# Routing phase of an MoE tower: raw expert matrices sent early to the place of their low parts, low parts on VectorE

## The chip, the core and the metric

The kernel runs on one core of one Trainium2 chip. The metric is the device time of one execution in microseconds. Before the change three runs took 632.74 us in the median (632.23 to 634.42). All rows below come from one execution that the hardware profiler recorded. Engines are named TensorE (PE, its weight loads PEld), VectorE (DVE), ScalarE (ACT), GpSimd (POOL) and SyncE (SP, which issues DMAs). L1401 is line 1401 of the kernel before.

## The reference, cut to what matters

A state-space kernel produces h (8 x 256 tokens x 256 channels), a causal attention block is added, and then a mixture of experts:

```
x      = layernorm(h)
logits = x @ router_w + router_b              # 2048 tokens, 8 experts
probs  = softmax(logits); the top two are kept, their probabilities are the weights
shared = gelu(x @ sw1 + sb1) @ sw2 + sb2
expert_out[e] = gelu(x @ rw1[e] + rb1[e]) @ rw2[e] + rb2[e]
h = h + shared + sum over the two kept experts of prob * expert_out
```

Each of the 8 experts has two matrices, 256x512 and 512x256, 512 KB each in f32, and the shared one has two of the same size.

## The kernel before, in words

The program has four phases one after the other, each a block in which the five engines run their own lists of instructions and wait for each other by semaphores; at the end of a block all engines meet. The phases are the state-space part, attention, the shared expert with the routing (`shared_and_routing_phase`, 363.7 to 463.9 us of the span), and the routed experts (`expert_phase`).

Matrix products keep nearly f32 accuracy by splitting each operand into a high part (a cast to fp32r, on ScalarE) and a low part (the operand minus its high part), and adding three products: high by high, high by low, low by high. So every matrix has to be split before it is used. The sixteen expert matrices and the two shared ones are numbered 0 to 17 in `MATS`: 0 and 1 are the shared ones, 2 + 2e and 3 + 2e those of expert e. Numbers 2 to 15 are split in the routing phase. The places of expert 7 (`HELD`) hold the shared matrices during that phase, so 16 and 17 are only loaded in it, and split in the phase of the experts.

In the routing phase:

- SP brings a raw matrix into one of two rooms `wst0` and `wst1`, by turns, with one DMA each (L1264). ScalarE writes the high part into `w1_all` or `w2_all` (`weights_high`, L1332), VectorE or GpSimd the low part beside it (`weights_low`, L1401, or L1287). The next load into that room waits for the low part of the matrix before (L1261, L1263). `POOL_MATS` says whose low part GpSimd makes: matrices 2 to 7. `matrices_at(j)` says at which job of the main loop a matrix is split.
- The logits come first, in eight halves h of 256 tokens: TensorE turns two normalised tiles (`turn_half`), ScalarE takes the high part (`x_high_half`, L1313), VectorE the low part (`x_low_half`, L1384), TensorE multiplies (`logits`), ScalarE adds the router's bias (`logits_out`, L1320), TensorE turns the result back. Ahead of the first `logits_out` ScalarE waits for all eight small constants, of which it needs the bias alone.
- Then VectorE works through the routing: softmax, the two best experts (to `sel_b`, L1454), ranks by way of two matrix products (L1674), tile numbers, and one-hot rows (`row_oh`, L1513), a chain in which nearly every instruction waits for the one before. Beside it TensorE runs the shared expert in sixteen jobs j (four chunks n of 512 tokens, four columns c each): `first_layer(j)` (L1603), gelu and its high part on ScalarE (L1360, L1364), its low part on GpSimd for the first ten jobs (L1282) and on VectorE for the last six (L1540), `second_layer(j)` (L1617), `turn_back` (L1634) and an addition to h on VectorE (`add_to_h`, L1408).
- TensorE's list ties the two together. `first_layer(4)` needs the low part of the second chunk (`x_low(1)`, L1390), which stands in VectorE's list in the middle of the routing chain. At job 10 TensorE inverts the placement with 32 products (L1662) of the one-hot rows; it waits for `row_oh` and for `add_to_h(0)` on VectorE, whose bank it reuses.
- GpSimd, after its low parts, waits for the inverted placement, fetches the first two token tiles (L1292) and loads the experts' first biases into `shared_place` with one DMA of 2 MB (L1295). It waits for that DMA to land, and only then meets the others at the block's end.

Of the kernel before, what the change touches and what calls it, by code (L numbers as in the profile page):

```python
# [6 lines left out]
F32 = mybir.dt.float32  # L7
# [1102 lines left out]
NE = 8  # L1110
# [8 lines left out]
def shared_and_routing_phase(nc, h_all, x_dram, router_w, router_b, sw1, sw2, sb1_t, sb2_t, idn, tri_b,  # L1119
                             rank8, tile_no, lanes_h, pair_code, w1_all, w2_all, w1, w2, stats, fetch_i, place_i, w_top, step_code,  # L1120
                             shared_place, b1_all, wst, w_in, spare, xin, x_in):

# [8 lines left out]
    POOL_JOBS = 10  # L1131
    POOL_MATS = range(2, 8)
    PAIRS_ = 2 * TILES
    INVERT_AT = 10
    CHUNK_AT = (3, 0, 1, 2)
    with ExitStack() as ctx:
# [3 lines left out]
        def sem(name):  # L1140
            return ctx.enter_context(nc.semaphore(name))
# [51 lines left out]
        const_in = sem("ro_const_in")  # L1193
        rw_in_done = sem("ro_rw_in")
        w_hi_done = sem("ro_w_hi_done")
        w_lo_done = sem("ro_w_lo_done")
        w_lo_g = sem("ro_w_lo_g")
        prep = sem("ro_prep")
# [36 lines left out]
        def parts(m):  # L1235

            e, second, _ = MATS[m]
            w, k = (w2_all, FC) if second else (w1_all, KC)
            return wst[m % 2][:].rearrange("p (k n) -> p k n", k=k), w[:, e, :, 0], w[:, e, :, 1]

        def matrices_at(j):

            return {1: [2], 2: [3], 3: [4], 4: [5]}.get(j, [j] if j >= 6 else [])

        block = ctx.enter_context(nc.Block())

        @block.sync
        def _(sp):
            sp.dma_start(rw_in[:], router_w.rearrange("(k p) e -> p k e", p=P)).then_inc(rw_in_done, 16)
            for m, (_, _, src) in enumerate(MATS[:2]):  # L1250
                sp.dma_start(parts(m)[0], src.rearrange("(k p) n -> p k n", p=P)).then_inc(w_in[m % 2], 16)
            for dst, src in ((rb[:], router_b.unsqueeze(1)), (tri[:], tri_b), (rk[:], rank8.unsqueeze(0).to_broadcast([P, NE])),
                             (tno[:], tile_no.unsqueeze(0).to_broadcast([P, SLOT_TILES])),
                             (b1c[:], sb1_t), (b2c[:], sb2_t),
                             (lanes[:], lanes_h.unsqueeze(0).to_broadcast([P, P])), (code_in[:], pair_code)):
                sp.dma_start(dst, src).then_inc(const_in, 16)
            for m, (_, _, src) in enumerate(MATS):
                if m < 2:
                    continue
                if m - 2 in POOL_MATS:  # L1260
                    sp.wait_ge(w_lo_g, m - 3)  # L1261
                else:
                    sp.wait_ge(w_lo_done, m - 1 if m < 4 else m - 1 - len(POOL_MATS))  # L1263
                sp.dma_start(parts(m)[0], src.rearrange("(k p) n -> p k n", p=P)).then_inc(w_in[m % 2], 16)  # L1264

        @block.gpsimd
        def _(g):
# [10 lines left out]
            for j in range(POOL_JOBS):  # L1278
                g.wait_ge(ghi_a, j + 1)
                if j >= 3:  # L1280
                    g.wait_ge(y_acc, j - 2)
                g.tensor_tensor(g_lo[j % 3][:], gl[j % 2][:], g_hi[j % 3][:].bitcast(F32), ALU.subtract).then_inc(glo_g, 1)  # L1282
                for m in matrices_at(j):
                    if m in POOL_MATS:
                        raw, hi, lo = parts(m)
                        g.wait_ge(w_hi_done, m + 1)
                        g.tensor_tensor(lo, raw, hi.bitcast(F32), ALU.subtract).then_inc(w_lo_g, 1)  # L1287
            g.wait_ge(xt_ps, HALVES + CH - 1)
            g.wait_ge(x_out, 16 * CH)
# [18 lines left out]
        def _(act):  # L1308
# [20 lines left out]
            def weights_high(m):  # L1329
                raw, hi, _ = parts(m)  # L1330
                act.wait_ge(w_in[m % 2], 16 * (m // 2 + 1))
# [12 lines left out]
            logits_out(HALVES - 1)  # L1344
            act.wait_ge(sub_done, 1)
            act.activation(pr, pr, ACT.Exp).then_inc(exp_done, 1)
            for n in range(CH):
                for c in range(FC):
# [18 lines left out]
                    for m in matrices_at(j):  # L1367
                        weights_high(m)
            output(act, CH - 1)

        @block.vector
        def _(v):
# [50 lines left out]
            for h in range(HALVES):  # L1423
# [108 lines left out]
            for n in range(CH):  # L1532
                for c in range(FC):
# [18 lines left out]
        def _(pe):  # L1552
# [95 lines left out]
            for j in range(JOBS):  # L1648
# [32 lines left out]
def expert_phase(nc, x_dram, y_dram, fetch_i, place_i, shared_place, b2_all, idn, w1_all, w2_all, step_code,  # L1681
# [8 lines left out]
    with ExitStack() as ctx:  # L1690
# [221 lines left out]
        def _(act):  # L1912
# [8 lines left out]
            def step(i, par, k):  # L1921
# [9 lines left out]
                if isinstance(i, int) and 1 <= i <= 8:  # L1931
                    m, c = (i - 1) // 4, (i - 1) % 4
                    act.wait_ge(w_in[m], 16 * (NE + 1))
                    raw, hi, _ = quarter(m, c)
# [75 lines left out]
def tower_kernel(nc, x_t, a_real_t, a_imag_t, b_t, log_dt, w_qkv, b_qkv, w_o, b_o, router_w, router_b,  # L2010
# [7 lines left out]
    with ExitStack() as ctx:  # L2018
# [10 lines left out]
        with (nc.sbuf_tensor("w_hi", [P, KC, 4 * DM], F32R) as w_hi, nc.sbuf_tensor("w_lo", [P, KC, 4 * DM], F32R) as w_lo,  # L2029
              nc.psum_tensor("psum", [P, 8, 512], F32) as psum):  # L2030
            with nc.sbuf_tensor("w_in", [P, KC, 4 * DM], F32) as w_in:
# [3 lines left out]
                            h_all, stats)  # L2035
        shared_place = sb("shared_place", [P, TILES * DM])
        w1_all = sb("w1_all", [P, NE, KC, 2, FF], F32R)
        w2_all = sb("w2_all", [P, NE, FC, 2, DM], F32R)
# [6 lines left out]
                                 tri_b, rank8, tile_no, lanes_h, pair_code, w1_all, w2_all, w1, w2, stats,  # L2045
                                 fetch_i, place_i, w_top, step_code, shared_place, b1_all, wst, w_in, spare, xin, x_in)
        expert_phase(nc, x_dram, y_dram, fetch_i, place_i, shared_place, b2_all, idn, w1_all, w2_all, step_code,
# [60 lines left out]
```

## Time and profile before

| | |
|---|---|
| median of three runs | 632.74 us (632.23 to 634.42) |
| profiled execution | 636.85 us, its span 635.1 us |
| granted TensorE clock, mean | 0.903 |
| busy of the span | PE 79%, DVE 70%, ACT 40%, POOL 46% |
| routing phase, 363.7 to 463.9 us | PE 76.0 us busy, DVE 74.1, ACT 53.1, POOL 42.4 |

The busy times of the last row are of 100.2 us. No engine fills the routing phase; each of the gaps has to be looked up by what ended it. The rows of this document are read so: start and duration in us, engine, line, operation, output and inputs, shape, count, and in brackets the idle time of the engine ahead of it with what ended it.

### The profile page before, as it was taken

To read this page: it belongs to the slowest core of one execution; us is meant where nothing else is said; L and a number is where in the kernel's file an instruction comes from. 1 tells how busy PE (TensorE), PEld (TensorE's weight loads), DVE (VectorE), ACT (ScalarE), POOL (GpSimd) and SP (SyncE) were. 2 spreads that over 40 slices of the span, in tenths; PEclk is the share of its full clock that TensorE was granted. 3 is DMA by queue.
4 is the path that set the end of the run, shared out by engine and by line. 5 is a ranking of instruction groups with operands and counts; after the bars stand their busy time and mean duration, and the time that the engine had idled before them with its cause. 6 is when DMAs were issued, how large, how long until landed. Compare 5 with 4: busy or idle time off the path is not lost. (4 is left out here: it accounts for less than half of the span.)

```text
span 635.1 us, 12313 instructions
## 1 busy us (share of the span) xinstructions
PE 500.2 (79%) x4044; PEld 380.5 (60%) x4059; DVE 442.7 (70%) x857; ACT 254.8 (40%) x491; POOL 294.0 (46%) x297
## 2 busy tenths in 40 slices
PE   0524575378999999999998577698779899999946
PEld 0423464355667666766665354586558688888835
DVE  7899967773859595866845267997448576777735
ACT  1312243216272644536263246375525243444431
POOL 2399965726354353425351223595025355555420
PEclk9856776789999999999999969798869899999988
DMA  7200002111120202021120052325732122222229
GB/s 155 76 1 1 0 0 79 29 39 42 26 68 1 68 0 66 0 66 36 30 66 1 2 188 87 99 68 165 246 127 75 59 74 75 75 74 77 63 96 335
DMA packets 29502, 45.02 MB, mean 71 GB/s; under 512 B 4961, under 2 KB 21089, under 8 KB 28961
## 3 DMA queue, kind: packets, MB, share of 16 engines
q1 hardware_dynamic: 23536, 28.00, 16.0%
q0 software_dynamic: 4464, 14.42, 6.8%
q10 hardware_dynamic: 1472, 2.23, 1.1%
q8 instruction: 16, 0.26, 0.2%
q14 instruction: 14, 0.11, 0.1%
HBM read 26.94 MB, written 9.31 MB: 57 GB/s over the span
## 5 line engine op out<-in xcount | busy, mean ns | idle before, releaser
L804 DVE TENSOR_REDUCE at_cm<-psum 128x2 f32<-128x512 f32 (+1 forms) x96 | 60.4, 684 | 48.6 <-remote 47.6
L693 POOL TENSOR_SCALAR_AFFINE_SELECT at_pt<-at_pt 128x512 f32<-128x512 f32 x64 | 42.8, 680 | 59.4 <-ACT at_pt L728 57.2
L728 ACT ACTIVATE at_pt<-psum 128x512 f32<-128x512 f32 x96 | 55.9, 600 | 18.7 <-PE psum L1015 16.1
L1834 POOL DMA_INDIRECT y_scratch<-ex_y,place_i x39 | 38.4, 985 | 51.2 <-DVE ex_y L1987 51.2
L1877 PE MATMUL ex_ps<-w_all,ex_h_hi 128*128 x156 | 59.4, 414 | 0.4 <-issue 0.4
L676 POOL TENSOR_TENSOR at_m<-at_qk,at_rope 128x256 f32<-128x256 f32 x32 | 33.2, 1059 | 54.8 <-DVE at_qk L812 54.8
L472 PE MATMUL psum<-s_a_re,s_zc 128*32 128x64 f32 x512 | 25.3, 297 | 40.3 <-DVE s_a_re L337 24.2
L1828 POOL DMA_INDIRECT spare<-x_scratch,fetch_i x37 | 35.8, 968 | 44.0 <-PE ex_ps L1850 34.2
L1860 PE MATMUL ex_ps<-w_all,ex_x_hi 128*128 x156 | 52.2, 417 | 4.0 <-issue 3.2
L1925 ACT CAST ex_h_hi<-ex_ps 128x512 fp32r<-128x512 f32 x39 | 22.9, 587 | 76.4 <-PE ex_ps L1867 76.4
L1972 DVE TENSOR_TENSOR ex_hb<-ex_ps,shared_place 128x512 f32<-128x512 f32 x39 | 27.0, 692 | 32.1 <-PE ex_ps L1860 17.0
L1014 PE MATMUL psum<-at_qm,at_ka 128*128 128x512 f32 x96 | 45.7, 476 | 0.0
L1879 PE MATMUL ex_ps<-w_all,ex_h_lo 128*128 x156 | 43.8, 281 | 0.0
L472 PEld LDWEIGHTS psum<-s_a_re,s_zc 128*32 128x32 f32 x512 | 18.2, 161 | 42.3 <-issue 38.4
L1012 PE MATMUL psum<-at_cz,at_select_b 128*128 128x256 bf16 (+1 forms) x256 | 37.6, 249 | 4.3 <-ACT at_cz L746 4.3
L1015 PE MATMUL psum<-at_qm,at_kb 128*128 128x512 f32 x96 | 38.0, 395 | 0.0
L1860 PEld LDWEIGHTS ex_ps<-w_all,ex_x_hi 128*128 128x128 f32 x156 | 28.1, 198 | 10.2 <-issue 5.1
L1877 PEld LDWEIGHTS ex_ps<-w_all,ex_h_hi 128*128 128x128 f32 x156 | 29.3, 188 | 5.8 <-issue 0.7
L1860 PE MATMUL ex_ps<-w_all,ex_x_lo 128*128 x78 | 32.1, 411 | 0.0
L991 PE MATMUL psum<-at_km,at_qc 128*128 128x512 f32 x64 | 31.2, 545 | 0.6 <-DVE at_cm L804 0.6
L1012 PEld LDWEIGHTS psum<-at_cz,at_select_b 128*128 128x128 bf16 x256 | 15.8, 98 | 25.1 <-issue 23.2
L439 POOL TENSOR_TENSOR s_a_im<-s_c_im,s_p 128x2048 f32 x8 | 29.7, 3722 | 1.9 <-POOL s_p L432 1.5
(294 smaller groups left out, 1463.7 us busy)
## 6 DMA issues: line engine op xcount, KB each, us to landing
wst<-in_rw SPq DMA_DIRECT2D x16, 512.0 KB, 3.7
at_km<-at_ka SPq DMA_DIRECT2D x32, 128.0 KB, 2.6
at_qm<-at_qc SPq DMA_DIRECT2D x32, 128.0 KB, 2.6
x_scratch<-shared_place POOLq DMA_DIRECT2D x4, 512.0 KB, 3.6
shared_place<-in_b_all POOLq DMA_DIRECT2D x1, 2048.0 KB, 8.7
shared_place<-y_scratch SPq DMA_DIRECT2D x8, 256.0 KB, 7.9
out<-h_all SPq DMA_DIRECT2D x8, 256.0 KB, 4.3
s_c_re<-in_x_t SPq DMA_DIRECT2D x2, 512.0 KB, 7.2
```

The lines of the kernel that those rows point to most:

```text
L472: last = pe.matmul(ps[half][32 * j:32 * j + 32, 64 * q:64 * q + 64], zc[half][:, 4 * q + j, :], a[half][:, 4 * q + j].rearrange("p b l -> ...
L693: g.affine_select(out=d, in_=d, compare_op=ALU.is_ge, fill=0.0, base=0, pattern=[[0, 4], [1, P]], channel_multiplier=-1).then_inc(msk_g, 1)
L728: act.activation(pt[n % 2][:, c * 512:(c + 1) * 512], ps[:, SCORE + u % 4, :], ACT.Exp, scale=1.0 / math.sqrt(HS)).then_inc(ex_a, 1)
L804: v.tensor_reduce(dst, ps[:, SCORE + u % 4].rearrange("p (h k) -> p h k", h=4 if c == 0 else 2), AX_X, ALU.max).then_inc(mx_v, 1)
L1012: pe.matmul(out[:, i * width:(i + 1) * width], selb[:, 4 * n + j, :], cz[:, SEQ - width:SEQ], start=i == 0, stop=False, skip_group_check=True)
L1014: pe.matmul(out, ka[par][:, n, keys], x, start=False, stop=False, skip_group_check=True)
L1015: pe.matmul(out, kb[par][:, n, keys], x, start=False, stop=True, skip_group_check=True).then_inc(sc_ps, 1)
L1828: g.indirect_dma_start(out=xin[i % 2], out_offset=None, in_=x_dram, in_offset=bass.IndirectOffsetOnAxis(ap=fetch_i[:, i:i + 1], axis=0)).t ...
L1834: g.indirect_dma_start(out=y_dram, out_offset=bass.IndirectOffsetOnAxis(ap=place_i[:, i:i + 1], axis=0), in_=yo[i % 2][:], in_offset=None) ...
L1860: last = pe.matmul(ps[:, par, :], x, w, start=n == 0, stop=n == len(pairs) - 1)
L1877: pe.matmul(ps[:, 4 + par, :], h_hi[par][:, c * P:(c + 1) * P], w.rearrange("p o s n -> p (o s n)"), start=c == 0, stop=False, skip_group_ ...
L1879: last = pe.matmul(ps[:, 4 + par, 0:DM], h_lo[par][:, c * P:(c + 1) * P], w[:, :, 0, :].rearrange("p o n -> p (o n)"), start=False, stop=c ...
```

## The change

All fourteen raw matrices 2 to 15 are sent one after the other right behind the constants, without a wait. Each lands where its own low part will stand: `raw1` and `raw2` are laid over the same memory as `w1_all` and `w2_all`, and the low part is computed in place. The rooms `wst` then serve only matrices 0, 1, 16 and 17. ScalarE waits for whole groups of landings (matrices 2 and 3, 4 to 7, 8 to 15). Matrices 2 and 3 are split during the logits, 4 to 13 at the jobs 2 to 13 of the main loop by the new `matrices_at`, all on VectorE; 14 and 15 get their high parts at job 13, and their low parts on GpSimd, between its two fetches and the 2 MB DMA of the biases. GpSimd's list loses its six low parts there. The router's bias comes right behind the router's matrix with the same semaphore, and the wait for the other constants moves to the first gelu.

```diff
-    POOL_MATS = range(2, 8)
+    POOL_MATS = (14, 15)
+    GROUPS = (2, 4, 8)
...
-            return wst[m % 2][:].rearrange("p (k n) -> p k n", k=k), w[:, e, :, 0], w[:, e, :, 1]
+
+            raw = wst[m % 2][:].rearrange("p (k n) -> p k n", k=k) if e == HELD else raw_rooms[second][:, e, :, 1]
+            return raw, w[:, e, :, 0], w[:, e, :, 1]
...
-            return {1: [2], 2: [3], 3: [4], 4: [5]}.get(j, [j] if j >= 6 else [])
+            return {2: [4], 5: [5], 7: [6], 8: [7], 9: [8], 10: [9], 11: [10], 12: [11], 13: [12, 13]}.get(j, [])
...
             sp.dma_start(rw_in[:], router_w.rearrange("(k p) e -> p k e", p=P)).then_inc(rw_in_done, 16)
+            sp.dma_start(rb[:], router_b.unsqueeze(1)).then_inc(rw_in_done, 16)
...
-                if m - 2 in POOL_MATS:
-                    sp.wait_ge(w_lo_g, m - 3)
-                else:
-                    sp.wait_ge(w_lo_done, m - 1 if m < 4 else m - 1 - len(POOL_MATS))
-                sp.dma_start(parts(m)[0], src.rearrange("(k p) n -> p k n", p=P)).then_inc(w_in[m % 2], 16)
+                if m >= 2 * NE:
+                    sp.wait_ge(w_lo_done, m - 2 * NE + 1)
+                sp.dma_start(parts(m)[0], src.rearrange("(k p) n -> p k n", p=P)
+                             ).then_inc(raw_in[group(m)] if m < 2 * NE else w_in[m % 2], 16)
...
-                for m in matrices_at(j):
-                    if m in POOL_MATS:
-                        raw, hi, lo = parts(m)
-                        g.wait_ge(w_hi_done, m + 1)
-                        g.tensor_tensor(lo, raw, hi.bitcast(F32), ALU.subtract).then_inc(w_lo_g, 1)
...
+            for m in POOL_MATS:
+                raw, hi, lo = parts(m)
+                g.wait_ge(w_hi_done, m + 1)
+                g.tensor_tensor(lo, raw, hi.bitcast(F32), ALU.subtract)
             g.dma_start(shared_place[:].rearrange("p (e f) -> p e f", e=NE),
                          b1_all.unsqueeze(0).to_broadcast([P, NE, FF])).then_inc(b1_in, 16)
...
-            act.wait_ge(rw_in_done, 16)
+            act.wait_ge(rw_in_done, 32)
...
-                if h == 1:
-                    act.wait_ge(const_in, 16 * 8)
                 logits_out(h - 1)
-                if h in (2, 4):
+                if h in (2, 4, 6):
                     weights_high(h // 2 - 1)
             logits_out(HALVES - 1)
+            weights_high(3)
...
+                    if j == 13:
+                        weights_high(14)
+                        weights_high(15)
...
-                if h in (3, 5):
+                if h in (3, 5, 7):
                     weights_low(h // 2 - 1)
-
-            v.wait_ge(const_in, 16 * 8)
+            weights_low(3)
+
+            v.wait_ge(const_in, 16 * 7)
...
                     for m in matrices_at(j):
-                        if m not in POOL_MATS:
-                            weights_low(m)
+                        weights_low(m)
...
+        with (nc.sbuf_tensor("raw1", [P, NE, KC, 2, FF], F32) as raw1, nc.sbuf_tensor("raw2", [P, NE, FC, 2, DM], F32) as raw2):
+            raw_rooms = (raw1, raw2)
```

How the lists move is shown at three places. The first is GpSimd's list of the routing phase, from its low parts of the gelus (`ro_g_lo`) on; `w_all` is a low part of a matrix. Before:

```order
L1282 TENSOR_TENSOR ro_g_lo<-ro_gelu,ro_g_hi 128x512
L1287 TENSOR_TENSOR w_all<-wst,w_all 128x4x256
L1282 TENSOR_TENSOR ro_g_lo<-ro_gelu,ro_g_hi 128x512 x2
L1287 TENSOR_TENSOR w_all<-wst,w_all 128x2x512
L1282 TENSOR_TENSOR ro_g_lo<-ro_gelu,ro_g_hi 128x512
L1287 TENSOR_TENSOR w_all<-wst,w_all 128x4x256
L1282 TENSOR_TENSOR ro_g_lo<-ro_gelu,ro_g_hi 128x512 x2
L1292 DMA spare<-x_scratch,fetch_i 128x256 x2
L1295 DMA shared_place<-in_b_all 128x4096
```

The same place in GpSimd's list now:

```order
L1289 TENSOR_TENSOR ro_g_lo<-ro_gelu,ro_g_hi 128x512 x10
L1294 DMA spare<-x_scratch,fetch_i 128x256 x2
L1300 TENSOR_TENSOR w_all<-raw,w_all 128x2x512
L1300 TENSOR_TENSOR w_all<-raw,w_all 128x4x256
L1301 DMA shared_place<-in_b_all 128x4096
```

The ten gelu parts stand without matrices between them, and two matrices stand ahead of the DMA of the biases.

The second place is VectorE's list at the end of the logits; L1384 is the low part of a half, L1435 the first instruction of the softmax. Before:

```order
L1401 TENSOR_TENSOR w_all<-wst,w_all 128x4x256
L1384 TENSOR_TENSOR ro_x_lo<-ro_ps,ro_x_hi 128x2x256 x2
L1435 TENSOR_REDUCE ro_s<-ro_ps 128x16
L1436 TENSOR_TENSOR spare<-ro_ps,ro_s 128x128
L1438 TENSOR_REDUCE ro_s<-spare 128x16
```

Now, where L1396 is the half and L1448 the softmax:

```order
L1413 TENSOR_TENSOR w_all<-wst,w_all 128x4x256
L1396 TENSOR_TENSOR ro_x_lo<-ro_ps,ro_x_hi 128x2x256 x2
L1413 TENSOR_TENSOR w_all<-raw,w_all 128x2x512
L1413 TENSOR_TENSOR w_all<-raw,w_all 128x4x256
L1448 TENSOR_REDUCE ro_s<-ro_ps 128x16
```

Two matrices have come between the last half and the softmax. The third place is VectorE's list behind the one-hot rows (L1513, `shared_place<-ro_lanes,ro_pr`), up to the first gelu part that VectorE makes itself. Before:

```order
L1513 TENSOR_TENSOR shared_place<-ro_lanes,ro_pr 128x2048 x2
L1408 TENSOR_TENSOR h_all<-ro_ps,h_all 128x512 x2
L1401 TENSOR_TENSOR w_all<-wst,w_all 128x2x512
L1401 TENSOR_TENSOR w_all<-wst,w_all 128x4x256
L1540 TENSOR_TENSOR ro_g_lo<-ro_gelu,ro_g_hi 128x512
```

Now:

```order
L1526 TENSOR_TENSOR shared_place<-ro_lanes,ro_pr 128x2048 x2
L1413 TENSOR_TENSOR w_all<-raw,w_all 128x2x512
L1413 TENSOR_TENSOR w_all<-raw,w_all 128x4x256
L1413 TENSOR_TENSOR w_all<-raw,w_all 128x2x512
L1420 TENSOR_TENSOR h_all<-ro_ps,h_all 128x512 x2
L1413 TENSOR_TENSOR w_all<-raw,w_all 128x4x256
L1413 TENSOR_TENSOR w_all<-raw,w_all 128x2x512
L1553 TENSOR_TENSOR ro_g_lo<-ro_gelu,ro_g_hi 128x512
```

Three matrices stand ahead of the first addition to h (`h_all<-ro_ps,h_all`), and the fourth and fifth behind it, where the first two stood.

## Rows read from the trace of the kernel before

**Rows 1.** The chain of waits, its first piece: start, length, what

```profile
464.17 0.67 PE ex_ps L1850 x2
```

**Rows 2.** TensorE in the routing phase, in order of time

```profile
370.15 1.05 PE L1560 MATMUL ro_ps<-ident,shared_place 128*128 128x128 f32 x4
...
408.02 0.47 PE L1603 MATMUL ro_ps<-ro_x_hi,w_all 128*128 128x512 f32 x1 [3.92 <-issue]
...
419.14 1.03 PE L1634 MATMUL ro_ps<-ident,ro_yt 128*128 128x128 f32 x8
...
429.50 0.97 PE L1662 MATMUL ro_ps<-ro_tile_val,shared_place 128*128 128x39 f16 x32 [0.25 <-DVE h_all L1408]
432.66 0.50 PE L1617 MATMUL ro_ps<-ro_g_hi,w_all 128*128 128x512 f32 x1 [2.19 <-POOL ro_g_lo L1282]
```

**Rows 3.** ScalarE in the routing phase, in order of time

```profile
373.21 0.46 ACT L1320 ACTIVATE ro_gelu<-ro_ps,ro_rb 8x256 f32<-8x256 f32 x1 [4.32 <-DMA ro_pair_code<-in_pair_code]
373.58 0.56 ACT L1313 CAST ro_x_hi<-ro_ps 128x512 fp32r<-128x512 f32 x1
...
385.78 0.46 ACT L1320 ACTIVATE ro_gelu<-ro_ps,ro_rb 8x256 f32<-8x256 f32 x1 [0.54 <-PE ro_ps L1573]
...
446.32 1.26 ACT L1305 ACTIVATE ro_yt<-ro_ps,ro_b 128x512 f32<-128x512 f32 x2
452.37 1.05 ACT L1332 CAST w_all<-wst 128x1024 fp32r<-128x1024 f32 x1 [4.79 <-DMA wst<-in_rw]
```

**Rows 4.** VectorE in the routing phase, in order of time

```profile
374.17 0.69 DVE L1384 TENSOR_TENSOR ro_x_lo<-ro_ps,ro_x_hi 128x512 fp32r<-128x512 f32 x1 [3.52 <-ACT ro_x_hi L1313]
...
383.10 1.28 DVE L1384 TENSOR_TENSOR ro_x_lo<-ro_ps,ro_x_hi 128x512 fp32r<-128x512 f32 x2
387.89 0.29 DVE L1435 TENSOR_REDUCE ro_s<-ro_ps 128x16 f32<-128x128 f32 x1 [3.51 <-PE ro_ps L1581]
...
394.68 2.00 DVE L1450 TENSOR_TENSOR spare<-spare,ro_s 128x128 f32<-128x128 f32 x1
...
398.69 1.53 DVE L1463 COPY spare<-spare 128x8 f32<-128x8 f32 x1
...
404.33 2.20 DVE L1477 COPY ro_e<-ro_e 128x4 f32<-128x4 f32 x1
...
406.63 1.29 DVE L1390 TENSOR_TENSOR ro_x_lo<-ro_ps,ro_x_hi 128x512 fp32r<-128x512 f32 x2
...
420.52 1.29 DVE L1390 TENSOR_TENSOR ro_x_lo<-ro_ps,ro_x_hi 128x512 fp32r<-128x512 f32 x2
421.72 6.43 DVE L1513 TENSOR_TENSOR shared_place<-ro_lanes,ro_pr 128x2048 f16<-128x2048 f16 x2
...
462.56 1.29 DVE L1408 TENSOR_TENSOR h_all<-ro_ps,h_all 128x512 f32<-128x512 f32 x2 [0.57 <-PE ro_ps L1634]
```

**Rows 5.** GpSimd in the routing phase, in order of time

```profile
394.14 2.40 POOL L1287 TENSOR_TENSOR w_all<-wst,w_all 128x1024 fp32r<-128x1024 f32 x1
396.50 1.31 POOL L1282 TENSOR_TENSOR ro_g_lo<-ro_gelu,ro_g_hi 128x512 fp32r<-128x512 f32 x1
...
404.17 2.33 POOL L1287 TENSOR_TENSOR w_all<-wst,w_all 128x1024 fp32r<-128x1024 f32 x1
...
425.97 4.43 POOL L1287 TENSOR_TENSOR w_all<-wst,w_all 128x1024 fp32r<-128x1024 f32 x1
...
442.57 0.60 POOL L1295 DMA_DIRECT2D shared_place<-in_b_all  x1
```

**Rows 6.** Low parts by engine: count, ns min/median/max, first and last start, form

```profile
L1401 DVE TENSOR_TENSOR w_all<-wst,w_all x10: 1218/1224/2204, 377.2 to 459.6; 128x1024 fp32r<-128x1024 f32 x10
...
L1287 POOL TENSOR_TENSOR w_all<-wst,w_all x6: 2332/2412/4426, 394.1 to 426.0; 128x1024 fp32r<-128x1024 f32 x6
```

**Rows 7.** DMA issues: output and input, issuer, count, KB, us to landing

```profile
shared_place<-in_b_all POOLq DMA_DIRECT2D x1, 2048.0 KB, 8.7
```

**Rows 8.** Busy time by engine in one stretch, granted clock, DMA share, GB/s

```profile
442.00:448.00 6.00, 5.23 (x23) 4.05 (x22) 4.66 (x6) 4.63 (x7) 1.17 (x2) 1.00 0.97 352
```

More of the change, by code:

```diff
@@ L1120, in shared_and_routing_phase @@
                              rank8, tile_no, lanes_h, pair_code, w1_all, w2_all, w1, w2, stats, fetch_i, place_i, w_top, step_code,
-                             shared_place, b1_all, wst, w_in, spare, xin, x_in):
+                             raw_rooms, shared_place, b1_all, wst, w_in, spare, xin, x_in):
     CH = 4
@@ L1194, in shared_and_routing_phase @@
         rw_in_done = sem("ro_rw_in")
+        raw_in = [sem(f"ro_raw_in{i}") for i in range(len(GROUPS))]
         w_hi_done = sem("ro_w_hi_done")
         w_lo_done = sem("ro_w_lo_done")
-        w_lo_g = sem("ro_w_lo_g")
         prep = sem("ro_prep")
@@ L1238, in parts, with group @@
             w, k = (w2_all, FC) if second else (w1_all, KC)
-            return wst[m % 2][:].rearrange("p (k n) -> p k n", k=k), w[:, e, :, 0], w[:, e, :, 1]
+            raw = wst[m % 2][:].rearrange("p (k n) -> p k n", k=k) if e == HELD else raw_rooms[second][:, e, :, 1]
+            return raw, w[:, e, :, 0], w[:, e, :, 1]
+        def group(m):
+            return 0 if m < 4 else 1 if m < 8 else 2
         def matrices_at(j):
-            return {1: [2], 2: [3], 3: [4], 4: [5]}.get(j, [j] if j >= 6 else [])
+            return {2: [4], 5: [5], 7: [6], 8: [7], 9: [8], 10: [9], 11: [10], 12: [11], 13: [12, 13]}.get(j, [])
         block = ctx.enter_context(nc.Block())
@@ L1249, in _ @@
             sp.dma_start(rw_in[:], router_w.rearrange("(k p) e -> p k e", p=P)).then_inc(rw_in_done, 16)
+            sp.dma_start(rb[:], router_b.unsqueeze(1)).then_inc(rw_in_done, 16)
             for m, (_, _, src) in enumerate(MATS[:2]):
                 sp.dma_start(parts(m)[0], src.rearrange("(k p) n -> p k n", p=P)).then_inc(w_in[m % 2], 16)
-            for dst, src in ((rb[:], router_b.unsqueeze(1)), (tri[:], tri_b), (rk[:], rank8.unsqueeze(0).to_broadcast([P, NE])),
+            for dst, src in ((tri[:], tri_b), (rk[:], rank8.unsqueeze(0).to_broadcast([P, NE])),
                              (tno[:], tile_no.unsqueeze(0).to_broadcast([P, SLOT_TILES])),
@@ L1330, in weights_high @@
                 raw, hi, _ = parts(m)
-                act.wait_ge(w_in[m % 2], 16 * (m // 2 + 1))
+                if m < 2:
+                    act.wait_ge(w_in[m], 16)
+                else:
+                    act.wait_ge(raw_in[group(m)], 16 * GROUPS[group(m)])
                 act.copy(hi, raw).then_inc(w_hi_done, 1)
-            act.wait_ge(rw_in_done, 16)
+            act.wait_ge(rw_in_done, 32)
             act.copy(rw_hi[:], rw_in[:]).then_inc(rw_s, 1)
@@ L1354, in _ @@
                         act.wait_ge(lgt_ps, HALVES)
+                        act.wait_ge(const_in, 16 * 7)
                     if j >= 2:
@@ L1669, in _ @@
                 if j == 2:
-                    pe.wait_ge(const_in, 16 * 8)
+                    pe.wait_ge(const_in, 16 * 7)
                     pe.wait_ge(sel_done, 1)
@@ L1932, in step @@
                     m, c = (i - 1) // 4, (i - 1) % 4
-                    act.wait_ge(w_in[m], 16 * (NE + 1))
+                    act.wait_ge(w_in[m], 32)
                     raw, hi, _ = quarter(m, c)
@@ L2045, in tower_kernel @@
                                  tri_b, rank8, tile_no, lanes_h, pair_code, w1_all, w2_all, w1, w2, stats,
-                                 fetch_i, place_i, w_top, step_code, shared_place, b1_all, wst, w_in, spare, xin, x_in)
+                                 fetch_i, place_i, w_top, step_code, raw_rooms, shared_place, b1_all, wst, w_in, spare, xin, x_in)
         expert_phase(nc, x_dram, y_dram, fetch_i, place_i, shared_place, b2_all, idn, w1_all, w2_all, step_code,
```

## The prediction

> **What bounds the kernel now.** I read the chain of waits first. Its first piece begins at 464.17 [rows 1], in the phase of the experts; from there TensorE's own products carry it to the end. So whatever moves 464.17 moves the end by as much, and the change touches nothing behind it. What sets 464.17 has to be read from the routing phase ahead. Its engine timelines show four places where TensorE or its supplier stands still. (1) ScalarE idles 4.32 us ahead of the first bias of the logits, for the last constant to land; VectorE then waits 3.52 for the next half [rows 3, 4]. (2) TensorE idles 3.92 us ahead of the first layer of job 4 (408.02) [rows 2], since `x_low(1)` stands at 406.63 in VectorE's routing chain [rows 4]. That chain is slow because of GpSimd: at 394.68 an instruction takes 2.00 us where one of its size takes 0.29 (387.89), and it ends just behind the matrix part that GpSimd ran from 394.14 for 2.40 us; the copy at 404.33 ends likewise just behind the one from 404.17 [rows 4, 5]. The two shut each other out for a whole instruction. (3) TensorE idles 2.19 us at 432.66 for GpSimd, which was late from a matrix part of 4.43 us [rows 2, 5]. (4) ScalarE waits 4.79 us at 452.37 for a raw matrix [rows 3].
>
> **The change part by part,** against the profiled execution (636.85 us, span 635.1); its 464.17 is the mark.
>
> *A, logits.* Without the wait for the constants the third half can be cast when TensorE has turned it, 370.15 + 1.05 = 371.20 [rows 2], against 373.58 [rows 3]: 2.3 earlier. From there VectorE keeps its pace, so its last half ends at 383.10 + 1.28 - 2.3 = 382.1 [rows 4]. The last bias ends 1.86 later (385.78 + 0.46 against 384.38 before) [rows 3, 4], 383.95. Two low parts were added ahead of the softmax: the first lies in the 3.51 us that VectorE idled there before 387.89 [rows 4], the second has to wait for its high part, 1.05 on ScalarE [rows 3], and takes 1.22 [rows 6]. The softmax starts at 386.25, not 387.89: -1.6.
>
> *B and C, routing chain.* The six matrix parts leave GpSimd; its ten gelu parts of 1.31 us stay and still shut VectorE out now and then [rows 5]. B: the stall at 394.68 goes, 2.00 - 0.29 = 1.7. C: of the copies at 398.69 and 404.33 no more than 0.29 each stays (they are smaller), 1.24 + 1.91 = 3.15 [rows 4]. Together `x_low(1)`, and job 4 with it, comes 1.6 + 1.7 + 3.15 = 6.45 earlier. Below, if gelu parts fall into the gaps: 1.31 less per hit, two hits.
>
> *D.* From job 4 to the turning back at 419.14 [rows 2] TensorE has work throughout; `x_low(2)` (420.52) hangs on it [rows 4], and moves by the same 6.45, to 414.07.
>
> *E, the added parts ahead of the inversion.* TensorE's inversion (429.50) waited 0.25 for VectorE's addition [rows 2]. VectorE now has, from 414.07: `x_low(2)` 1.2; two one-hot rows; three low parts that were not there, 3 x 1.22; the addition 1.29 [rows 4, 6]. The one-hot rows took 6.43 with GpSimd in between; the GpSimd part at 425.97 was held 4.43 - 2.41 = 2.0 us by the second, so one alone is about 2.1 (an estimate) [rows 4 to 6]. VectorE alone: 1.2 + 4.2 + 3.66 + 1.29 = 10.35, so 424.4. Three gelu parts of 1.31 become due there, and if each takes its turn, 428.35. From above, with the full 6.43 and two turns more, 414.07 + 1.2 + 6.43 + 3.66 + 1.29 + 2.62 = 429.3. I take 428.0, near the turns, since at 421.72 they did alternate. So of 6.45 gained only 1.5 arrives; TensorE is ready 6.45 before 429.25 and stands there over 5 us.
>
> *F.* The stall of 2.19 behind the inversion goes [rows 2], as GpSimd has no backlog. ScalarE's output of the third chunk, 446.32 [rows 3], comes 1.5 + 2.19 = 3.7 earlier, 442.6.
>
> *G, a new last wait.* At job 13 ScalarE now has four high parts behind that output; the raw data landed long ago, so the 4.79 of (4) is gone. The third is done at 442.6 + 1.26 + 3 x 1.05 = 447.0 [rows 3]. Then GpSimd makes two low parts, 2 x 2.41 [rows 6], 451.8, and only then issues the 2 MB DMA that stood at 442.57 before [rows 5]. It needs 8.7 us to land [rows 7]: 460.5. The block's end waits for it. Before, the last addition ended at 462.56 + 1.29 = 463.85 and the next phase began 0.32 later [rows 1, 4]; now it begins at 460.8. TensorE and VectorE are done sooner: from the high part at 452.37 to 463.85 there were 11.5 us, from the same one (447.0) that is 458.5.
>
> Bounds of G: a GpSimd part took 2.33 to 4.43 [rows 6]; the DMA moved while others filled the queues (352 GB/s at 97% share) [rows 8], and 2.1 MB at that rate alone are 6.0 us (an estimate), so 6.0 to 8.7. I take the row.
>
> *The raw loads.* Fourteen DMAs, 7.3 MB, without waits, issued right behind the constants, of which the last had landed at 373.21 [rows 3]. At 352 GB/s [rows 8] they need 21 us, to 394; the last group is first wanted after job 8, past 419.14 - 6.45 = 412.7 [rows 2], so six tenths of the rate would do. Matrices 2 and 3, 1 MB, are the first in the queue and wanted towards 382. I cost them at nothing; if the first group were late, ScalarE would stand with the last half behind it, at most 2 us.
>
> The Trainium skill speaks against B and C: "Perfetto Trace Analysis", section "Optimizing Scalar/DVE Operations", holds that work moved between VectorE and GpSimd may not help, as they share an SBUF port. By that the low parts would cost the port the same wherever they stand; the last rival prices this as a mechanism of the kernel. The rows agree that the two shut each other out, but a part holds 1.22 us on VectorE against 2.41 on GpSimd [rows 6], and the chain no longer contains it.
>
> **Sum.** 464.17 to 460.8 is -3.4 us: 636.85 becomes 633.4 for a profiled execution. Unprofiled runs lie 4.1 lower (632.74), and I apply the shift there: 629.3.
>
> **Rivals.**
> *R1, the added wait is cheap.* VectorE gets through E undisturbed (424.4). For it: GpSimd's port time falls by six parts. Against: the alternation at 421.72. Then G comes 3.6 earlier with the DMA as in the row: -7.0, 625.7.
> *R2, slower: the biases come too late.* GpSimd's two parts meet VectorE's last gelu parts and take 4.43 each [rows 6], and the inversion is where it was (upper bound of E, 429.3). Then 442.6 + 1.3 = 443.9; high part 448.3; 8.86 more 457.2; 8.7 more 465.9; the phase at 466.2: +2.0, 634.8. It decides once the DMA is issued past 464.17 - 0.32 - 8.7 = 455.1.
> *R3, no change.* The first gains are eaten at the inversion and the DMA takes the rest. If the chain gains nothing in B and C (GpSimd's gelu parts take the gaps, the low parts on VectorE take them from those), `x_low(2)` is at 418.9, the inversion at 432.8, the phase at 460.8 + 4.8 = 465.6: +1.5, 634.2. With half of B and C it is -0.9, 631.8.
>
> **How the numbers follow.** My forecast (gain between 1.9 and 5.5) 0.52; R1 0.13; R3 and its half 0.22; R2 0.13. A measurement of this kernel tells about 0.3% (1.9 us) from no change. Faster 0.52 + 0.13 = 0.65, same 0.22, slower 0.13. The range goes from a little past R1, 625.0, to short of R2, 634.6; about 0.18 lies outside.
>
> **What would show it.** A: no wait ahead of the first bias, softmax near 386. B and C: no VectorE instruction of the chain above 1.6 us, job 4 near 401.5. E: TensorE idle 4 to 6 us ahead of the inversion, put down to `h_all`. G: GpSimd waiting for the bias DMA while all others have reached the block's end, issue near 452. I am wrong if the inversion comes before 425 or past 430, if the last to end is the addition to h, or if a high part waits for a raw matrix.

## The result, and the profile after

| | before | after |
|---|---|---|
| median of ten runs | 633.37 us (631.01 to 639.11) | 628.13 us (625.48 to 630.77) |
| profiled execution, its span | 636.85, 635.1 us | 628.28, 626.5 us |
| routing phase, first memset of GpSimd to first product of the next phase | 100.49 us | 94.76 us |

The ratio of the times is 0.9887, interval 0.9856 to 0.9919. By the interval the kernel is faster by 5.1 to 9.1 us, between the two medians by 5.2. Two runs of the experiments, at 1644.25 and 757.01 us, lie far off the others of their kernels and are left out of the medians below. The two profiled executions reach the routing phase at different times although the change touches nothing ahead of it, as these rows of GpSimd show, the first of before, the second of after (start, length, engine, line, operation, tiles; in brackets idle time and its end):

```profile
363.68 0.11 POOL L1268 MEMSET ro_mhalf<- 128x16 f32 x1 [9.05 <-POOLq L507]
```

```profile
360.68 0.11 POOL L1275 MEMSET ro_mhalf<- 128x16 f32 x1 [9.05 <-POOLq L507]
```

So 3.0 us of the difference between the two traces lie ahead of the change and are no part of it; in the other traces this mark stands between 360.67 and 366.30. Lengths below are counted from this memset, and 3.0 is added to a time of after where it is set beside one of the prediction. The phase then became 5.73 us shorter, which agrees with the times; 3.4 was forecast.

TensorE after, which answers to [rows 1, 2]: the first job behind the turn of the second chunk (job 4), the inversion, and the first product of the next phase.

```profile
397.05 0.47 PE L1615 MATMUL ro_ps<-ro_x_hi,w_all 128*128 128x512 f32 x1 [1.17 <-issue]
...
421.63 1.23 PE L1674 MATMUL ro_ps<-ro_tile_val,shared_place 128*128 128x39 f16 x32 [4.94 <-DVE h_all L1420]
422.69 0.77 PE L1629 MATMUL ro_ps<-ro_g_hi,w_all 128*128 128x512 f32 x1
...
455.44 1.09 PE L1862 MATMUL ex_ps<-ident,spare 128*128 128x128 f32 x4 [4.81 <-PEq L1137]
```

The idle time of 3.92 us ahead of job 4 is down to 1.17, and the product behind the inversion no longer waits 2.19 for GpSimd. Two waits of nearly 5 us have come in their place: one for VectorE's addition to `h`, one at the end of the phase, 4.81 where 1.21 stood before (line 1137 is the block's closing wait).

VectorE after, which answers to [rows 4]:

```profile
383.10 0.28 DVE L1448 TENSOR_REDUCE ro_s<-ro_ps 128x16 f32<-128x128 f32 x1
...
388.27 1.27 DVE L1461 TENSOR_TENSOR spare<-spare,ro_rank 128x128 f32<-128x128 f32 x1
...
389.89 1.12 DVE L1463 TENSOR_TENSOR spare<-spare,ro_s 128x128 f32<-128x128 f32 x1
391.04 0.29 DVE L1467 TENSOR_TENSOR ro_sel_b<-spare 128x128 bf16<-128x128 f32 x1
...
392.07 0.17 DVE L1476 COPY spare<-spare 128x8 f32<-128x8 f32 x1
...
395.39 0.17 DVE L1490 COPY ro_e<-ro_e 128x4 f32<-128x4 f32 x1
...
395.65 1.29 DVE L1402 TENSOR_TENSOR ro_x_lo<-ro_ps,ro_x_hi 128x512 fp32r<-128x512 f32 x2
...
407.93 1.29 DVE L1402 TENSOR_TENSOR ro_x_lo<-ro_ps,ro_x_hi 128x512 fp32r<-128x512 f32 x2 [1.34 <-ACT ro_x_hi L1333]
409.14 5.57 DVE L1526 TENSOR_TENSOR shared_place<-ro_lanes,ro_pr 128x2048 f16<-128x2048 f16 x2
414.63 5.66 DVE L1413 TENSOR_TENSOR w_all<-raw,w_all 128x1024 fp32r<-128x1024 f32 x3
420.21 1.28 DVE L1420 TENSOR_TENSOR h_all<-ro_ps,h_all 128x512 f32<-128x512 f32 x2
...
442.60 1.07 DVE L1553 TENSOR_TENSOR ro_g_lo<-ro_gelu,ro_g_hi 128x512 fp32r<-128x512 f32 x1 [1.73 <-ACT ro_g_hi L1373]
443.84 2.62 DVE L1553 TENSOR_TENSOR ro_g_lo<-ro_gelu,ro_g_hi 128x512 fp32r<-128x512 f32 x1 [0.17 <-ACT ro_g_hi L1373]
...
450.23 1.29 DVE L1420 TENSOR_TENSOR h_all<-ro_ps,h_all 128x512 f32<-128x512 f32 x2 [2.57 <-PE ro_ps L1646]
```

The copies that took 1.53 and 2.20 us take 0.17 each (392.07, 395.39). Behind `x_low(2)` (407.93) stand the one-hot rows and three low parts, and only then the addition that TensorE's inversion waits for.

GpSimd and the DMA issues after, which answer to [rows 5 to 7] (the second: output and input, issuer, count, KB each, median us to landing):

```profile
409.22 3.34 POOL L1289 TENSOR_TENSOR ro_g_lo<-ro_gelu,ro_g_hi 128x512 fp32r<-128x512 f32 x1 [1.48 <-ACT ro_g_hi L1373]
...
440.47 5.45 POOL L1300 TENSOR_TENSOR w_all<-raw,w_all 128x1024 fp32r<-128x1024 f32 x2 [11.25 <-ACT w_all L1341]
445.86 0.59 POOL L1301 DMA_DIRECT2D shared_place<-in_b_all  x1
```

```profile
raw<-in_rw SPq DMA_DIRECT2D x14, 512.0 KB, 10.9
...
shared_place<-in_b_all POOLq DMA_DIRECT2D x1, 2048.0 KB, 8.5
```

The bias DMA goes out at 445.86 and lands at 454.36, 2.8 us behind the end of VectorE's last addition (450.23 + 1.29 = 451.52). It is the last to end.

ScalarE after, which answers to [rows 3]. The only wait for a DMA that is left is the one ahead of its first instruction of the phase, for the router's matrix and bias, and that ends 1.88 us behind the phase's start, as it did before (1.90). No high part waits for a raw matrix.

```profile
362.56 0.20 ACT L1344 CAST ro_rw_hi<-ro_rw_in 128x16 fp32r<-128x16 f32 x1 [6.20 <-DMA ro_rb<-in_router_b]
...
367.39 0.46 ACT L1326 ACTIVATE ro_gelu<-ro_ps,ro_rb 8x256 f32<-8x256 f32 x1 [1.50 <-PE ro_ps L1585]
...
436.29 1.26 ACT L1311 ACTIVATE ro_yt<-ro_ps,ro_b 128x512 f32<-128x512 f32 x2
437.44 3.89 ACT L1341 CAST w_all<-raw 128x1024 fp32r<-128x1024 f32 x4
```

### The profile page after: what moved, and what is told of

The parts are those of the page before. It is cut to its first block and busy times, and to the rows that moved or that the text cites. A ratio compares the mean times of both kernels' runs of the same rounds, so it can differ in the third digit from the quotient of the medians.

```text
span 626.5 us, 12326 instructions
## 1 busy us (share of the span) xinstructions
PE 494.9 (79%) x4058; PEld 377.1 (60%) x4059; DVE 440.3 (70%) x861; ACT 254.8 (41%) x491; POOL 283.8 (45%) x293
## 6 DMA issues: line engine op xcount, KB each, us to landing
raw<-in_rw SPq DMA_DIRECT2D x14, 512.0 KB, 10.9
```

## The experiments

Each is set against the changed kernel, by the length of the phase (94.76 there), unless it says otherwise. Times are medians with the lowest and the highest run, and `...` in a diff marks lines left out. A length comes from one profiled execution of each kernel. The stretches that an edit does not touch come out alike within 0.15 us up to the inversion (softmax at 22.32 to 22.45, job 4 to `x_low(2)` 10.87 to 10.92). Behind it they spread more: from the inversion to ScalarE's output of the third chunk 14.24 to 14.83, and for the bias DMA 7.4 to 9.0 to its landing. What follows the phase takes 166.8 to 172.5 us in the ten traces, so the effect of an edit is read from the phase, and the times confirm it roughly.

**1. The wait for all constants put back** into the changed kernel, ahead of the logits' first bias, the router bias again behind the two shared matrices.

```diff
-            sp.dma_start(rb[:], router_b.unsqueeze(1)).then_inc(rw_in_done, 16)
...
-            for dst, src in ((tri[:], tri_b), ...
+            for dst, src in ((rb[:], router_b.unsqueeze(1)), (tri[:], tri_b), ...
...
+                if h == 1:
+                    act.wait_ge(const_in, 16 * 8)
                 logits_out(h - 1)
...
```

> The changed kernel with ScalarE's wait for all eight constants put back ahead of the first logits bias. Measure: the routing phase, from GpSimd's first instruction in it to TensorE's first product of the experts' phase (100.5 us before, 94.8 changed). Theory (every step of the routing chain is on the path, as VectorE's one-hot rows and low parts end just ahead of the inversion): the softmax comes 1.6 to 2.9 us later and the phase grows by as much, to 96.4 to 97.7. Rival (TensorE stands 4.9 us ahead of the inversion anyway, so a delay in the logits is swallowed there): the phase stays at 94.8, within 0.4.

Measured: 629.02 us (627.36 to 631.09), ratio to before 0.9931 (0.9898 to 0.9963); phase 95.27. The softmax came 0.99 later, the inversion still 0.98 later, the end 0.51: less than the theory had, and more than the rival. So the gain of the early bias is carried to the inversion, and half of it reaches the end. The other half is lost between the inversion and ScalarE's output of the third chunk, 14.24 us here against 14.66 in the changed kernel, and the traces show it on TensorE: it gets from the inversion to its next turning back in 5.62 us instead of 6.04. Its granted clock is 0.50 in both kernels over the four us from the inversion on; over the next four it is 0.79 in the changed kernel and 0.90 here (busy us and counts of PE, PEld, DVE, ACT and POOL, then the granted clock as a share of full speed, DMA share and GB/s):

```profile
425.63:429.63 4.00, 4.00 (x19) 3.31 (x19) 1.93 (x4) 1.66 (x3) 2.15 (x2) 0.79 0.11 33
```

```profile
427.02:431.02 4.00, 4.00 (x21) 3.33 (x21) 2.35 (x5) 2.07 (x4) 2.16 (x2) 0.90 0.12 33
```

Why the clock rose earlier here is not shown.

**2. The router bias alone sent early,** in the kernel before.

```diff
+            sp.dma_start(rb[:], router_b.unsqueeze(1)).then_inc(rw_in_done, 16)
...
-            act.wait_ge(rw_in_done, 16)
+            act.wait_ge(rw_in_done, 32)
...
-                if h == 1:
-                    act.wait_ge(const_in, 16 * 8)
                 logits_out(h - 1)
...
```

> The kernel before with the router bias alone sent early, right behind the router's weights, and ScalarE waiting for the other constants only ahead of the first Gelu. Raw matrices and low parts stay as before. Prediction's step A says that the softmax starts 1.6 us earlier than in the kernel before (24.21 from the phase's start) and that the gain goes through to the end: phase 100.49 - 1.6 = 98.9. Putting the wait back into the changed kernel cost 1.0 at the softmax and 0.5 at the end; by that the phase takes 99.5 to 100.0. The kernel with early loads and low parts on GpSimd started its softmax at 21.41, so a rival is that the early bias alone gives 2.8 and the phase takes 97.7.

Measured: 631.66 us (628.5 to 635.77), ratio to before 0.9968 (0.9939 to 0.9997); phase 97.61, 2.88 shorter than before, the softmax 2.64 earlier. The rival's size holds. Behind the wait there was more than 1.6: in the changed kernel the splitting of matrices 2 and 3 ahead of the softmax takes 0.85 of it back (22.42 from the phase's start instead of 21.57).

**3. Early loads, low parts left on GpSimd:** matrices 2 to 7 on GpSimd and 8 to 15 on VectorE as before, with the early raw loads and the early bias of the change.

```diff
-    POOL_MATS = (14, 15)
+    POOL_MATS = range(2, 8)
...
-            return {2: [4], 5: [5], 7: [6], 8: [7], 9: [8], 10: [9], 11: [10], 12: [11], 13: [12, 13]}.get(j, [])
+            return {1: [2], 2: [3], 3: [4], 4: [5]}.get(j, [j] if j >= 6 else [])
...
```

> The changed kernel with the early raw loads and the early router bias, but the low parts divided as before the change: matrices 2 to 7 on GpSimd between its gelu parts, 8 to 15 on VectorE in the last jobs, none in the logits and none ahead of the first addition. Theory A (the gain is the relief of VectorE's chain from GpSimd's matrix parts): softmax to job 4 takes 20 us again instead of 14, only the 2 to 3 us of the logits are kept, phase about 97.5. Theory B (the early loads are what pays: no constant wait, no wait for raw data at the end, and no late bias DMA; what the moved low parts gain in the chain they lose again ahead of the inversion and at the end): phase 92.5 to 95, no slower than the changed kernel.

Measured: 626.20 us in the median of three runs (624.32 to 626.44), ratio to before 0.9856 (0.9776 to 0.9937); phase 92.59. VectorE's long copies are back, as these rows of it show (the first where [rows 4] have 398.69, the second where they have 404.33):

```profile
395.76 1.53 DVE L1471 COPY spare<-spare 128x8 f32<-128x8 f32 x1
...
401.52 2.27 DVE L1485 COPY ro_e<-ro_e 128x4 f32<-128x4 f32 x1
```

Job 4 comes 5.36 later than in the changed kernel, and yet the phase is 2.17 shorter, as neither of the two new waits is there: theory B holds. In the order that the change gave it, moving the low parts lost 2.2 us; the early sending of matrices and bias alone is worth 100.49 - 92.59 = 7.90.

**4. Low parts 4, 5, 6 behind the addition** that the inversion waits for.

```diff
                     for m in matrices_at(j):
-                        weights_low(m)
+                        if m > 6:
+                            weights_low(m)
                     if c == FC - 1 and n >= 1:
                         add_to_h(n - 1)
+                    if j == 7:
+                        for m in (4, 5, 6):
+                            weights_low(m)
```

> The changed kernel with the low parts of matrices 4, 5 and 6 moved on VectorE from ahead of the first addition to h to behind it. Theory (they hold the inversion up by their own time): TensorE's wait ahead of the inversion falls from 4.9 us to about 1.2 (3 x 1.22 less, and up to 2 more where GpSimd's gelu parts lose their turns among them), and the phase shrinks by 3 to 4 us, to about 91.3. Rival (GpSimd's three gelu parts take VectorE's port there in any case, and the parts moved behind delay VectorE's next chunk instead): the wait falls, but the phase stays within 1 us of 94.8.

Measured: 623.48 us (623.18 to 631.07), ratio to before 0.9831 (0.977 to 0.9891); phase 90.72. TensorE in this kernel:

```profile
421.90 0.98 PE L1678 MATMUL ro_ps<-ro_tile_val,shared_place 128*128 128x39 f16 x32
...
428.90 0.81 PE L1650 MATMUL ro_ps<-ident,ro_yt 128*128 128x128 f32 x4 [2.74 <-DVE ro_tile_val L1533]
...
456.82 1.09 PE L1866 MATMUL ex_ps<-ident,spare 128*128 128x128 f32 x4 [3.74 <-PEq L1137]
```

The inversion has no idle time ahead of it and comes 5.15 earlier in the phase. But the low parts make TensorE wait at their new place too: it idles 2.74 us ahead of the turning back until VectorE, behind the moved low parts, has copied the inverted placement (line 1533). So 2.97 of the 5.15 are left at ScalarE's output of the third chunk and at GpSimd's issue of the bias DMA. The end, which still waits for that DMA, comes 4.04 earlier, as the DMA landed in 7.4 us here and in 8.5 in the changed kernel; what made that 1.1 is not shown.

**5. The bias DMA ahead of GpSimd's two low parts.**

```diff
+            g.dma_start(shared_place[:].rearrange("p (e f) -> p e f", e=NE),
+                         b1_all.unsqueeze(0).to_broadcast([P, NE, FF])).then_inc(b1_in, 16)
             for m in POOL_MATS:
...
-            g.dma_start(shared_place[:].rearrange("p (e f) -> p e f", e=NE),
-                         b1_all.unsqueeze(0).to_broadcast([P, NE, FF])).then_inc(b1_in, 16)
```

> The changed kernel with GpSimd's 2 MB DMA of the biases ahead of its two low parts instead of behind them. Theory (the landing of that DMA ends the phase, TensorE standing 4.8 us at the end): the DMA is issued near 429 and landed by 438 on the changed kernel's scale, the last addition to h (451.5) ends the phase, TensorE starts 3.5 us earlier, phase 91.2. Rival (GpSimd's two low parts, or the DMA held up by VectorE, take the place of the wait): less than 1.5 us gained.

Measured: 625.59 us (625.14 to 626.5), ratio to before 0.9864 (0.9802 to 0.9925); phase 91.34. GpSimd, then the end on VectorE and TensorE:

```profile
429.23 0.59 POOL L1297 DMA_DIRECT2D shared_place<-in_b_all  x1
...
440.64 5.45 POOL L1302 TENSOR_TENSOR w_all<-raw,w_all 128x1024 fp32r<-128x1024 f32 x2 [10.82 <-ACT w_all L1341]
```

```profile
450.40 1.29 DVE L1420 TENSOR_TENSOR h_all<-ro_ps,h_all 128x512 f32<-128x512 f32 x2 [2.56 <-PE ro_ps L1646]
```

```profile
452.01 1.09 PE L1862 MATMUL ex_ps<-ident,spare 128*128 128x128 f32 x4 [1.21 <-PEq L1137]
```

The addition to `h` is last again, 0.32 ahead of the next phase's first product, as before the change. What the changed kernel waited for at its end was the bias, late by its place behind the low parts, worth 3.42.

**6. A longer idle time ahead of job 4:** low parts 2 and 3 taken from ahead of the softmax to right behind the selection.

```diff
-                if h in (3, 5, 7):
+                if h in (3, 5):
                     weights_low(h // 2 - 1)
-            weights_low(3)
...
             v.tensor_tensor(sel_b[:], oh1, oh2, ALU.add).then_inc(sel_done, 1)
+            weights_low(2)
+            weights_low(3)
```

> The changed kernel with VectorE's low parts 2 and 3 taken from ahead of the softmax and put right behind the selection, so that TensorE's idle time ahead of job 4 is longer by about 2 x 1.2 = 2.4 us: 3.6 instead of 1.17. The work from job 4 to x_low(2) is the same. Theory: this stretch was 1.6 us shorter than in the kernel before because TensorE's clock did not fall behind the short idle time; with 3.6 us of idle time the granted clock falls again (under .9 in the first 4 us) and the stretch takes 12.3 to 12.7 us instead of 10.88. Rival: the stretch was shorter because no low part of GpSimd runs beside it; then it stays at 10.9 and the clock at 1.00. The softmax comes 1.0 earlier (21.4), as VectorE reaches it without the two low parts.

Measured: 629.69 us (628.67 to 635.85), ratio to before 0.9959 (0.9923 to 0.9996); phase 98.02. The softmax comes 0.76 earlier, of 1.0 expected. TensorE's idle time ahead of job 4 is 3.70, and from job 4 to `x_low(2)` it takes 12.55 us instead of 10.88. The four us from 2 us behind the start of job 4, first before the change, then after, then here, where the four us ahead of them stand too (columns as in experiment 1):

```profile
410.02:414.02 4.00, 4.00 (x17) 3.53 (x16) 3.72 (x9) 2.69 (x4) 2.63 (x2) 0.68 0.00 0
```

```profile
399.05:403.05 4.00, 4.00 (x22) 3.35 (x21) 3.66 (x11) 3.00 (x6) 1.95 (x2) 1.00 0.00 0
```

```profile
399.27:403.27 4.00, 2.00 (x6) 1.63 (x7) 3.65 (x16) 0.00 (x0) 0.00 (x0) 0.81 0.04 13
403.27:407.27 4.00, 4.00 (x19) 3.44 (x18) 3.65 (x13) 1.77 (x3) 1.31 (x1) 0.76 0.00 0
```

Fully busy in these four us in all three, TensorE gets 17, 22 and 19 products done, at a granted clock of 0.68, 1.00 and 0.76. No low part of GpSimd runs here, so the theory of the clock holds and the rival falls. Put off by 1.78 at job 4, the kernel is 3.45 behind at `x_low(2)` and 3.26 at the end.

**7. The moves of 4 and 5 together.** The diff is the sum of the two.

> The changed kernel with both moves that paid singly: VectorE's low parts 4, 5, 6 behind the first addition to h, and the bias DMA ahead of GpSimd's two low parts. Theory: the two waits stand one behind the other on one chain, TensorE's 4.94 us before the inversion and its 4.81 us at the end, so the gains add: 4.04 + 3.42 = 7.46, the phase from GpSimd's first memset to the next phase takes 94.76 - 7.46 = 87.3 us, the time is about 628.1 - 7.5 = 620.7. Rival: with the inversion 5 us earlier GpSimd and the DMA queues meet the end sooner and the gains overlap: the phase takes 90.7 or more, as with the first move alone, about 624.

Measured: 623.99 us (619.6 to 625.23), ratio to before 0.9836 (0.9791 to 0.9881); phase 88.14. Of 7.46 expected, 6.62 came; the time's median is higher than that of experiment 4, which ran beside other runs of the kernel before, and the two intervals overlap, so the phase decides here. TensorE at the end:

```profile
451.76 0.63 PE L1866 MATMUL ex_ps<-ident,spare 128*128 128x128 f32 x4 [1.21 <-PEq L1137]
```

The rival falls, as the phase is 2.58 shorter than with the first move alone. The gains add, less what the last addition holds: it ends 3.02 earlier than in the changed kernel and is now the last. The 4.04 in the sum also held the 1.1 of the DMA's quicker landing, on which the end does not hang here.

**8. The same, and low parts 2 and 3 put into VectorE's last wait.**

```diff
-                if h in (3, 5, 7):
+                if h in (3, 5):
                     weights_low(h // 2 - 1)
-            weights_low(3)
...
+            weights_low(2)
+            weights_low(3)
             add_to_h(CH - 1)
```

> The kernel with both moves, and VectorE's low parts 2 and 3 taken from ahead of the softmax to the 2.57 us in which VectorE waits for the last sums of the output. Theory: in the changed kernel VectorE, not TensorE, is last at the softmax; without the two low parts the softmax starts at 21.4 instead of 22.4 and 1.0 us goes through to the end: phase 86.3, about 619.7. Rival: the time after the inversion is set by ScalarE's high parts and TensorE's jobs, and the last addition is put off by the two low parts by as much as they gave: no difference from the kernel with both moves.

Measured: 619.83 us in the median of five runs (617.23 to 623.0), ratio to before 0.9797 (0.9748 to 0.9846); phase 87.57. VectorE at the softmax and at the end:

```profile
382.47 0.29 DVE L1446 TENSOR_REDUCE ro_s<-ro_ps 128x16 f32<-128x128 f32 x1 [3.10 <-PE ro_ps L1597]
```

```profile
445.16 1.21 DVE L1413 TENSOR_TENSOR w_all<-raw,w_all 128x1024 fp32r<-128x1024 f32 x1
446.67 1.29 DVE L1420 TENSOR_TENSOR h_all<-ro_ps,h_all 128x512 f32<-128x512 f32 x2 [0.29 <-PE ro_ps L1650]
```

The softmax comes 0.56 earlier than with both moves alone and then waits for TensorE's logits; 0.57 reach the end. 1.0 was expected. This is the best version found: 2.0% below the kernel before (1.5 to 2.5), and 7.19 us less phase than the changed kernel. TensorE's wait of 2.74 behind the inversion, as in experiment 4, is still in it.

## Why the prediction was right, and where it was not

The predicted time was 629.3 us, the measured 628.13; the direction, the chain and both new waits were as told; the reasoning of step D failed. By steps, as lengths between neighbouring marks:

| step | from, to | predicted | measured |
|---|---|---|---|
| A | phase start, softmax | 22.57 | 22.42 |
| B | softmax, end of selection | 8.35 | 8.23 |
| C | end of selection, job 4 | 6.92 | 5.72 |
| D | job 4, `x_low(2)` | 12.50 | 10.88 |
| E | `x_low(2)`, inversion | 13.93 | 13.70 |
| F | inversion, output of third chunk | 14.6 | 14.66 |
| G | output, GpSimd's first low part | 4.4 | 4.18 |
| G | two low parts | 4.82 | 5.39 |
| G | bias DMA | 8.7 | 8.5 |
| G | landing, next phase | 0.3 | 1.08 |
| | sum | 97.09 | 94.76 |

The sum is 2.33 too long. The steps up to `x_low(2)` were forecast 3.1 too long and G 0.9 too short, and that the two errors take part of each other away is luck.

*A* is right as a sum; experiment 2 shows its two halves, 2.64 from the wait that went and 0.85 back for matrices 2 and 3 (2.3 and 0.66 in the prediction's terms). Where their low parts alone are taken away, in experiment 6, 0.76 of the 0.85 come back.

*B* is right as a sum, by other terms: the instruction that took 2.00 still takes 1.12 (389.89), but the selection itself, 1.23 before, takes 0.29. These rows of VectorE before belong to B and C:

```profile
396.72 1.23 DVE L1454 TENSOR_TENSOR ro_sel_b<-spare 128x128 bf16<-128x128 f32 x1
...
403.08 1.15 DVE L1477 COPY ro_e<-ro_e 128x2 f32<-128x2 f32 x1
```

*C* was too small by 1.2. It named two long copies of the chain; a third, 1.15 us at 403.08 before, went as well (0.17 after), and the two came down to 0.17 each where 0.29 was allowed. The slow instructions should have been listed whole, not the two longest.

*D* is the step whose reasoning failed: it took the stretch as fixed work that only moves. TensorE was granted less than full clock in it before and full clock after. Experiment 3 kept the idle time (4.11 us) and needed 12.66 us; experiment 6 brought it back (3.70) and needed 12.55; in all kernels with 1.16 to 1.19 us of idle time it was 10.87 to 10.92. So the shorter wait made TensorE's work behind it 1.6 us shorter as well. The Trainium skill has the rule that would have asked for this: "Perfetto Trace Analysis", section "Matmul Optimizations", says that the matmul engine scales its power by its utilization and that products should run back to back. The granted clocks of 0.68 and 1.00 agree. That the whole 1.6 us came through took a second thing. The prediction had `x_low(2)` hang on TensorE alone, but before the change VectorE's own chain, slowed by GpSimd, was ready for it at 420.42 and ScalarE's high part at 420.48, as these rows show:

```profile
417.98 2.44 DVE L1507 TENSOR_TENSOR ro_tile_val<-ro_tile_val,ro_pair_code 128x1248 f16<-128x1248 f16 x1
```

```profile
419.41 1.07 ACT L1327 CAST ro_x_hi<-ro_ps 128x512 fp32r<-128x512 f32 x2 [0.84 <-PE ro_ps L1603]
```

VectorE needed 12.40 us for this from the start of job 4, and needs 9.55 after the change. With a faster TensorE alone the stretch would have stayed near 12.4 (an estimate from these rows); with VectorE relieved alone it did, in experiment 6, where VectorE was ready after 9.56 and the stretch took 12.55.

*E* is right: 4.94 us of waiting for `h_all` were forecast as more than 5. GpSimd's and VectorE's instructions took turns, as the 3.34 us of a gelu part at 409.22 (1.31 undisturbed, [rows 5]) and 5.66 us for three low parts show. Experiment 4 shows the cause: behind the addition the low parts cost the inversion nothing (they cost 2.74 further on). But since the steps ahead, C and D above all, brought `x_low(2)` 3.1 earlier than forecast, the inversion came at 424.6 on before's scale, and the prediction had said that it would be wrong below 425. That mark fell: it stood for R1, a cheap wait, and was reached by C and D with the wait at its full length. The mark should have been a length, not a time.

*F* is right as a sum, within the spread of this stretch (14.24 to 14.83 in the kernels of the same order); the clock of 0.50 behind the new wait, which experiment 1 shows, had no term in it. The last wait of *G* is right; experiment 5 confirms it. G's terms were off by +0.57 for the low parts and +0.8 behind the landing. The two low parts ran beside VectorE's last gelu parts, which took 1.07 and 2.62 us (442.60, 443.84) instead of 0.69. The Trainium skill's page "SBUF — State Buffer", section "SBUF: two separate sides", calls the pair of ports an exclusive lock and not a split of bandwidth; the rows agree, as an instruction of the one engine grows by what is left of one of the other: the 2.62 are 1.93 more than 0.69, beside a GpSimd part of 2.41 undisturbed.

*The raw loads* cost nothing, as forecast: ScalarE waited for no raw matrix, though the median one took 10.9 us to land.

The rule of the Trainium skill that the prediction set against B and C ("Perfetto Trace Analysis", section "Optimizing Scalar/DVE Operations"), that moving work between VectorE and GpSimd may not help, was half right. In the order of the change the move lost 2.2 us (experiment 3), for two new waits that follow from the places the parts were given. With both waits mended the phase takes 88.14 and with the low parts best placed 87.57, against 92.59 with them on GpSimd: 4.5 to 5.0 for the move, where the order with them on GpSimd was not improved.

R1 did not come, as the added wait was there at its full length. R2 did not come: GpSimd's two parts took 5.39 together and not 8.86, and the bias DMA went out at 448.9 on before's scale, 6.2 ahead of the point from which R2 decides, of which C and D gave 2.8. R3 did not come: it took B and C for lost to GpSimd's gelu parts, and both came whole as sums.

## What to carry to other kernels

When side work is moved off an engine, look for what is queued behind its new place: here three low parts of 1.22 us ahead of one addition made TensorE wait 4.94 us, and a DMA issued behind two low parts ended the phase 3.4 us late. Both waits went by order alone, though the first came back in part, as 2.74 us, at the low parts' next place. Where a wait of TensorE gets shorter, ask also at which clock the work behind it ran. State a mark by which a step can fail as the length between two events, since a time moves with every step ahead of it.

## What the runs showed of the hardware that was not expected

After TensorE had stood idle for 3.7 to 4.1 us it worked at a granted clock of 0.68 to 0.76 over the four us from 2 us behind the start of job 4; after 1.17 us of idle time at 1.00. From job 4 to its next turning back TensorE then needed 11.12 to 11.17 us instead of 9.48 to 9.53. The new wait of 4.94 us ahead of the inversion did the same: 0.50 over the four us that follow, and 1.00 in the same place in experiment 4, where the wait is gone. With the router bias alone sent early and 3.95 us of idle time, the clock fell further and the stretch took 13.28 us:

```profile
406.03:410.03 4.00, 2.00 (x5) 1.65 (x6) 3.65 (x16) 0.00 (x0) 0.01 (x1) 0.52 0.55 131
410.03:414.03 4.00, 4.00 (x17) 3.44 (x16) 3.65 (x12) 2.25 (x3) 1.65 (x2) 0.62 0.00 0
```

A granted clock of 0.52 says that of the two levels, 1.2 and 2.4 GHz, nearly the whole first stretch had the lower; TensorE was busy for 2.00 of its 4.00 us. What makes this fall deeper than the one in the kernel before (0.89 and then 0.68 in the same two places, with 3.92 us of idle time) stays open.
